# A decoder layer: another order of VectorE and ScalarE in a tile of the first attention, other places of the filling products

### Which function is being tuned?

```python
# x (16,128,256), ctx (16,128,256), mask (16,1,256); f32
x = x + attn(layernorm(x))           # einsum over positions l (16), causal, 16 heads of 16
x = x + xattn(layernorm(x), ctx, mask, mask)
x = x + ffn(layernorm(x))

def attn(x, weight_qkv, weight_out):         # x is (l, n, e)
    q, k, v = split(einsum('lne,fe->lnf', x, weight_qkv)); q = q * 16 ** -0.5
    attn = softmax(where(causal, einsum('lnhd,mnhd->nhlm', q, k), -inf))
    return einsum('lne,fe->lnf', einsum('nhlm,mnhd->lnhd', attn, v), weight_out)

def xattn(target, source, target_mask, source_mask, Wq, bq, Wk, bk, Wv, bv):  # (b, 128, t)
    q, k, v = Wq @ target + bq, Wk @ source + bk, Wv @ source + bv    # 16 heads of 8
    dot = einsum('bhdt,bhds->bhts', q, k) / sqrt(8)
    dot = mask * dot - (1 - mask) * 1e6
    return einsum('bhts,bhds->bhdt', softmax(dot) * mask, v)

def ffn(x, ...):                             # 256 -> 704 -> 256, int weights, (w - 128) * scale
    return qlinear(silu(qlinear(x, wq_gate)) * qlinear(x, wq_up), wq_down)
```

### Which lines change?

In the first stage VectorE does the sum, its statistics and the short steps of both norms before the first row maximum, and the four row maxima follow each other with one copy between. ScalarE copies q between the exponentials of group 2, no longer in group 1. The sum no longer waits for the copy of v, and the copy of v waits for the sum. GpSimd's work on mask and weights comes one tile later. In the second stage the filling products in slots 2, 3, 5, 6, 7 and 9 go; others are added behind the first v product, behind the k product of batch 2 and at the start of the kernel. The norm of batch 2 moves from slot 3 to slot -13.

```diff
--- before.py
+++ after.py
@@ -401,8 +401,9 @@
                 for _ in range(products):
                     mm(bank[7][:, 0:width], pad[:, 0:P], pad[:, 0:width], start=True, stop=True)
 
+            pe.wait_ge(sem("consts_set"), 1)
+            keep_busy(2, 256)
             pe.wait_ge(sem("ident_loaded"), 16)
-            pe.wait_ge(sem("consts_set"), 1)
 
             def stage1(at):
                 c, a, b, y = at
@@ -419,6 +420,8 @@
                     for h in range(EH):
                         last = nc.tensor.transpose(bank[0][:, h * P:(h + 1) * P], xn1[c[1]][:, h * P:(h + 1) * P], ident[:])
                     last.then_inc(sem("xt_full"), 1)
+                    if n == 0:
+                        keep_busy(1, 256)
 
                 def scores():
 
@@ -612,9 +615,6 @@
                             if kt == 1:
                                 last.then_inc(sem("t_full"), 1)
 
-                if t in (2, 3, 5, 6, 7, 9):
-                    keep_busy(1, 256)
-
                 n = due(t, 32)
                 if n is not None:
                     down(n, 1)
@@ -630,6 +630,8 @@
                     for kt in range(2):
                         last = mm(bank[6][:, kt * P:(kt + 1) * P], c_in[n % RING][:, kt * P:(kt + 1) * P], wv2[:], start=True, stop=True)
                     last.then_inc(sem("v_full"), 1)
+                    if n == 0:
+                        keep_busy(3, 512)
 
                 n = due(t, 33)
                 if n is not None:
@@ -688,6 +690,8 @@
                     keep_busy(1, 512)
                 elif m == 1:
                     keep_busy(3, 512)
+                elif m == 2:
+                    keep_busy(1, 512)
                 elif n in (0, 1):
                     keep_busy(4, 512)
 
@@ -745,7 +749,7 @@
                     act.wait_ge(sem("max1_done"), 4 * n + g + 1)
                     at_least(act, sem("pt1_full"), 4 * n + g - 3)
                     for h in range(4):
-                        if h == 2 and g == 1 and a:
+                        if h == 2 and g == 2 and a:
                             q_copied()
                         head = 8 * (h // 2) + 2 * g + h % 2
                         last = nc.scalar.activation(prob1[g][:, h, :], bank[2 + g][:, h * P:(h + 1) * P], ACT.Exp,
@@ -780,7 +784,7 @@
                     if n == 0:
                         act.wait_ge(sem("consts_set"), 1)
                     if y:
-                        act.wait_ge(sem("y1_full"), number(y) + 1)
+                        act.wait_ge(sem("y1_ready"), number(y) + 1)
                     act.wait_ge(sem("v1_full"), n + 1)
                     at_least(act, sem("pv1_done"), n - RING + 1)
                     for odd in range(2):
@@ -941,8 +945,6 @@
 
                     yn, yr = number(y), y[1]
                     dve.wait_ge(sem("y1_full"), yn + 1)
-                    if a:
-                        dve.wait_ge(sem("v1_set"), number(a) + 1)
                     dve.wait_ge(sem(f"x_loaded{yn % X_RING}"), 16 * (yn // X_RING + 1))
                     at_least(dve, sem(f"y_placed{yr}"), 16 * y[0])
                     v.tensor_tensor(y1[yr][:], bank[1][:, E:2 * E], x_tile[yn % X_RING][:], ALU.add).then_inc(sem("y1_ready"), 1)
@@ -952,10 +954,13 @@
                     dve.wait_ge(sem("y1_ready"), yn + 1)
                     v.bn_stats(stats2[:, yn, :], y1[y[1]][:]).then_inc(sem("stats2_set"), 1)
 
-                def moments():
+                def mean():
                     yn = number(y)
                     dve.wait_ge(sem("stats2_set"), yn + 1)
                     v.bn_aggr(mv2[:, yn, :], stats2[:, yn, :]).then_inc(sem("mv2_set"), 1)
+
+                def variance():
+                    yn = number(y)
                     dve.wait_ge(sem("mv2_set"), yn + 1)
                     v.tensor_scalar(mv2[:, yn, 1:2], mv2[:, yn, 1:2], EPS, None, ALU.add).then_inc(sem("var2_set"), 1)
 
@@ -985,34 +990,34 @@
                     ln1_stats(ahead)
                 if b:
                     turned_out(1)
+                if y:
+                    summed()
+                    stats()
+                if b:
                     bn, br = number(b), b[1]
                     dve.wait_ge(sem("prob1_ready"), 4 * bn + 4)
                     at_least(dve, sem("r1_full"), bn - RING + 1)
                     v.reciprocal(rden1_s[:], den1[br][:]).then_inc(sem("rden1_s_set"), 1)
+                if y:
+                    mean()
+                if b:
                     dve.wait_ge(sem("rden1_s_set"), bn + 1)
                     v.tensor_reduce(rden1[br].rearrange("p c (h d) -> p (c h) d", d=DH1),
                                     rden1_s[:].unsqueeze(2).unsqueeze(3).broadcast_to([P, HEADS, DH1, 1]),
                                     AX_X, ALU.max).then_inc(sem("rden1_set"), 1)
+                if ahead:
+                    ln1_mean(ahead)
+                if y:
+                    variance()
+                if ahead:
+                    ln1_var(ahead)
                 if a:
                     row_max(0)
                 if b:
                     turned_out(3)
                 if a:
-                    row_max(1)
-                if y:
-                    summed()
-                if a:
-                    row_max(2)
-                if y:
-                    stats()
-                if ahead:
-                    ln1_mean(ahead)
-                if a:
-                    row_max(3)
-                if ahead:
-                    ln1_var(ahead)
-                if y:
-                    moments()
+                    for g in range(1, 4):
+                        row_max(g)
 
             laid_out(4, TILES, stage1)
             dve.wait_ge(sem("w2_loaded"), 16 * 8)
@@ -1250,18 +1255,18 @@
             def stage1(at):
                 c, _, _, y = at
                 n = number(c) if c else None
-                if n == 1:
+                if n == 2:
                     mask_parts()
-                elif n == 2:
+                elif n == 3:
                     mask_terms(0)
-                elif n == 3:
+                elif n == 4:
                     mask_terms(1)
-                elif n in (4, 5):
-                    rows_filled((q_dram, k_dram)[n - 4], n - 4)
-                elif n in (6, 7, 8):
-                    shifted(n - 6)
-                elif n in (9, 10, 11):
-                    scaled(n - 9)
+                elif n in (5, 6):
+                    rows_filled((q_dram, k_dram)[n - 5], n - 5)
+                elif n in (7, 8, 9):
+                    shifted(n - 7)
+                elif n in (10, 11, 12):
+                    scaled(n - 10)
                 if n and n + 1 < TILES:
                     ln1(n + 1)
                 if y:
@@ -1299,10 +1304,11 @@
                     pool.wait_ge(sem("k_mid_set"), n + 1)
                     g.tensor_tensor(k6[:, 4, :], kr[:], k6[:, 3, :], ALU.subtract).then_inc(sem("k_lo_set"), 1)
 
-                n = due(t, -13)
-                if n is not None and n >= 2:
+                n = 2 if t == -13 else due(t, -13)
+                if n is not None and (n > 2 or t == -13):
                     r = n % RING
                     if n == 2:
+                        pool.wait_ge(sem("xn2_set"), 2)
                         for q in range(RING):
                             pool.wait_ge(sem(f"y_placed{q}"), 16 * len(range(q, TILES, RING)))
                         pool.wait_ge(sem("ln2_placed"), 16 * TILES)
```

### Where does the old version spend its time?

One profiled execution on the slowest core, in us unless ns is written; L12 is line 12 of the kernel. 1 busy time (PEld: TensorE's weight loads), 2 busy tenths in 40 slices (PEclk: granted clock), 3 DMA queues, 4 the chain that ended last, 5 costly groups with the idle time before them and its releaser, 6 DMA issues.

```text
span 559.5 us, 12905 instructions
## 1 busy us (share of the span) xinstructions
PE 500.5 (89%) x4773; PEld 340.3 (61%) x4773; DVE 394.4 (70%) x710; ACT 344.7 (62%) x1042; POOL 198.4 (35%) x263
## 2 busy tenths in 40 slices
PE   4698888988986969769999999999999999999897
PEld 3486666766764434335666666666656666655676
DVE  4477676776776357567878897887887888776342
ACT  1577768767776224665766776676676776566621
POOL 3657657451120143133523523533452452111110
PEclk9899999999999965797999999999999999999999
DMA  5705411121031366367467447556745744610210
GB/s 155 229 4 112 96 31 29 20 37 23 12 55 42 100 154 172 79 170 189 101 164 181 127 138 184 135 137 165 188 110 146 194 106 125 143 60 30 86 57 19
DMA packets 68926, 60.20 MB, mean 108 GB/s; under 512 B 8128, under 2 KB 63232, under 8 KB 68864
## 3 DMA queue, kind: packets, MB, share of 16 engines
q1 hardware_dynamic: 68128, 57.29, 40.1%
q0 software_dynamic: 736, 2.10, 1.6%
HBM read 31.83 MB, written 25.17 MB: 102 GB/s over the span
## 4 chain that ended last, share of the span: by engine, by line
PE 40%; DMA 12%; DVE 4%; ACT 4%; issue 3%; SPq 2%; POOL 2%; ACTq 0%; DVEq 0%; POOLq 0%
PE bank L553 11%; PE bank L539 8%; PE bank L569 6%; DMA o_dram<-ints 6%; PE score L585 4%; PE bank L610 4%; DMA small<-o_dram 4%; DMA k_dram<-small 1%; ACT wide L835 1%; PE bank L678 1%; PE bank L631 1%; DVE small L1052 1%; POOL small L1300 1%; PE bank L402 1%; PE bank L686 1%
## 5 line engine op out<-in xcount | busy, mean ns | idle before, releaser
L835 ACT ACTIVATE wide<-bank 128x512 f32<-128x512 f32 x256 | 139.1, 597 | 53.9 <-PE bank L610 52.7
L1092 DVE TENSOR_REDUCE nmax<-score 128x4 f32<-128x1024 f32 x128 | 154.7, 1217 | 14.4 <-PE score L585 13.8
L539 PE MATMUL bank<-wide,va 128*16 128x256 f32 x1024 | 67.0, 392 | 4.3 <-DVE small L1109 1.2
L610 PE MATMUL bank<-qs,turned 56*128 56x256 bf16 x512 | 53.9, 278 | 3.8 <-ACT wide L835 3.2
L553 PE MATMUL bank<-small,w_gate 128*128 128x128 f32 x352 | 50.4, 286 | 5.2 <-DVE mid L1032 2.9
L585 PE MATMUL score<-turned,qs 56*128 56x256 bf16 x512 | 53.9, 292 | 0.9 <-DMA qs<-q_dram 0.7
L553 PEld LDWEIGHTS bank<-small,w_gate 128*128 128x128 f32 x352 | 42.6, 191 | 15.6 <-ACT small L824 6.7
L1029 DVE SCALAR_TENSOR_TENSOR small<-small,bank 128x256 f32<-128x256 f32 x44 | 18.3, 416 | 45.0 <-ACT small L804 45.0
L553 PE MATMUL bank<-small,w_up 128*128 128x128 f32 x352 | 47.9, 279 | 0.0
L569 PE MATMUL bank<-w_down,mid 128*128 128x256 f32 x168 | 46.4, 398 | 1.3 <-DVE mid L1032 1.2
L751 ACT ACTIVATE small<-score,nmax 128x128 f32<-128x128 f32 x128 | 45.7, 370 | 1.6 <-DVE nmax L938 1.6
(11 more groups left out here) (148 smaller groups left out, 1005.2 us busy)
## 6 DMA issues: line engine op xcount, KB each, us to landing
o_dram<-ints SPq DMA_DIRECT2D x15, 512.0 KB, 5.5
turned<-k_dram SPq DMA_DIRECT2D x32, 224.0 KB
qs<-q_dram SPq DMA_DIRECT2D x32, 224.0 KB
k_dram<-small SPq DMA_DIRECT2D x16, 384.0 KB, 3.7
q_dram<-small SPq DMA_DIRECT2D x16, 384.0 KB, 3.4
small<-o_dram SPq DMA_DIRECT2D x32, 128.0 KB, 2.9
wide<-in_x SPq DMA_DIRECT2D x16, 128.0 KB
x_all<-small SPq DMA_DIRECT2D x16, 128.0 KB
```

The lines of the kernel that those rows point to most:

```text
L539: last = mm(bank[6][32 * g:32 * g + 2 * DH2, s * E:(s + 1) * E], va[n % RING][:, kt, 8 * s + 4 * quad + g, :], prob2[quad][:, g, s, kt * E ...
L610: last = mm(bank[4 + s][:, kt * E:(kt + 1) * E], ks[r][rows, k, kt * P:(kt + 1) * P], qs[r][rows, k, :], start=True, stop=True)
L835: nc.scalar.activation(prob2[quad][:, k % 4, s, :], bank[4 + s][:], ACT.Exp).then_inc(sem("prob2_ready"), 1)
L1092: v.tensor_reduce(nmax2[r].rearrange("p (s k a) -> p k s a", s=2, k=SLOTS)[:, k], score[k % 2].rearrange("p s (a t) -> p s a t", a=2), AX_ ...
```

### How fast was the old version?

| what | before |
|---|---|
| median of 3 runs | 557.4 us (557.28 to 558.59) |
| profiled execution | 561.33 us, span 559.5 us |
| PE, DVE, ACT, POOL busy in the span | 500.5, 394.4, 344.7, 198.4 us |
| one tile of the first stage (the same line seen again) | 10.2 us |
| in it VectorE's sum L948, statistics L953 | 0.41, 0.42 us |
| L905, L910, L958, L960 | 0.17, 0.14, 0.17, 0.15 us |
| a reduction over a bank L938, a copy L966 | 0.69, 0.68 us |
| reduction of a slot in the second stage, L1092 | 1.22 us |
| granted clock, 25 to 30 us | 0.56 |
| granted clock, 200 to 230 us | 0.50 |
| granted clock, 230 to 235 and 235 to 250 us | 0.93, 1.00 |

### What was expected?

A loop of waits sets the first stage's 10.2 us tile, with TensorE's own work the next limit; savings of 15 + 4.5 + 4 + 1 = 24.5 us led to 533 us, range 526 to 543 us.

### Did it help?

The edit saved 5.3% of the run time.

The changed kernel takes 529.1 us, the median of four runs (525.81 to 531.21), beside 558.0 us of the kernel before on the same chip. The ratio is 0.9467, with a 95% interval of 0.9407 to 0.9528: 28.9 us less.

What follows compares the result with a forecast made beforehand.

Steps and rivals of the forecast that it cites:

- the steady tiles: First stage: removing ScalarE's 2.07 us wait before the q copy saves 1.2 us a tile, some 12.5 times, 15 us.
- the start: Start of the kernel: TensorE's 3.77 us wait for tile 2 goes, with much of the low clock behind it: 4.5 us.
- the first scores of the second stage: Second stage: of 5.7 us in filling products and a norm wait some 4 are won, plus 1 us from the clock.
- the tile at 9.0 us: First stage: a steady tile falls from 10.2 to 9.0 us, TensorE's own work of close to 8.9 us being next limit.
- 1 us more from the clock: Second stage: added products fill TensorE's idle 2.89 us before the k product; if the clock holds a while, 1 us more.
- a clock that without filling products stays at half well into the full batches: Second stage: half clock well past 230 us, full batches each up to 20 us longer, 562 us; slower given 0.04.

### Why the total was right and two of its terms were not

The forecast was 533 us with 526 to 543 as its range; 529.1 us were measured. Its sum had 15 us for the steady tiles, 4.5 us for the start and 5 us for the first scores of the second stage.

**The main cause.** The new order on VectorE and ScalarE in the first stage made the kernel faster. Put alone into the kernel before, it gave 534.0 us beside 560.1 and a tile of 8.24 us in place of 10.2. Before, VectorE reached k_wide, the masked copy of k for which ScalarE waits before it copies q, only after row maxima mixed with the sum and its statistics, ScalarE stood 2.07 us a tile before the copy of q, and the exponentials behind it and the next scores came later by that. The prediction named this wait and it was the right one. It also takes both halves: VectorE's order alone left 1.0 us of the wait and a tile of 9.13 us, the later copy of q alone 0.7 us and 8.96 us.

**The term that was too small: the tile at 9.0 us.** The forecast took TensorE's busy time, 8.93 us of a tile, as the next limit. The limit was TensorE, but at 8.24 us. (No product in such a tile waits; one weight load still stands 0.33 us for a reduction of VectorE, and whether the tile could go below 8.24 us was not tried.) The busy time had waits inside it, as the timeline of TensorE before shows, and behind it the same steps in the changed kernel:

```profile
41.73 1.13 PE L495 MATMUL score<-mid,turned 128*128 128x256 f32 x4
43.93 0.66 PE L457 MATMUL score<-ident,small 128*128 128x128 f32 x4 [1.07 <-ACT small L751]
...
46.14 0.39 PE L433 MATMUL bank<-bias_rows,one_hot 32*128 32x512 bf16 x1
46.72 0.38 PE L433 MATMUL bank<-bias_rows,one_hot 32*128 32x512 bf16 x1 [0.20 <-ACT small L751]
...
47.90 0.44 PE L521 MATMUL bank<-ident,small 128*128 128x128 f32 x2
```
```profile
35.14 1.13 PE L498 MATMUL score<-mid,turned 128*128 128x256 f32 x4
36.10 0.60 PE L460 MATMUL score<-ident,small 128*128 128x128 f32 x4
...
38.16 0.39 PE L436 MATMUL score<-bias_rows,one_hot 32*128 32x512 bf16 x2
...
39.35 0.44 PE L524 MATMUL bank<-ident,small 128*128 128x128 f32 x2
```

Before, from the v product (L495) to the next transpose are 2.20 us, of which only 1.07 are called idle; in the changed kernel, with nothing to wait for, the same step takes 36.10 - 35.14 = 0.96 us. So 1.24 us were to be had there. From the first mask product (L433, 46.14) to L521 are 1.76 us, since the last bank's mask product waited for the last exponentials; in the changed kernel the step takes 39.35 - 38.16 = 1.19 us. These two make 1.81 of the 1.97 us. The bar of a matmul runs on past the moment at which the next starts: the v product's is 1.13 us long, and the next product starts after 0.96. Where the engine waits, such a tail counts as busy. The Trainium skill, "Perfetto Trace Analysis", section "Identifying the Most-Contended Engine", says that TensorE's matmul busy share is not a good measure of how close a kernel is to its limit, and names the share of the weight loads beside one other measure. This trace agrees: the busy time fell from 8.93 to 8.24 us for the same products, and the weight loads stayed at 7.0 us. The page's reason, that pipelined products look smaller in the trace, is not what is seen here: the busy time of the waiting engine was too large. Twelve tiles of 1.97 us are 23.6 us, and the last tiles of the stage gave 2.1 more, where 15 us were forecast.

**The start.** TensorE waited 3.77 us for the norm of tile 2, which stood behind the mask terms on GpSimd, and ran at a granted clock of 0.56 from 25 to 30 us. The forecast gave 4.5 us. With GpSimd's work one tile later and nothing else changed, the second stage began 6.2 us sooner and the kernel took 552.0 us beside 560.1. In the changed kernel tile 3 is transposed 35.61 - 29.60 = 6.0 us sooner. The mechanism held, the size was low by about 1.5 us.

**The term that did not come: 5 us in the first scores.** Four filling products of about 1.15 us and a wait of 1.10 us for the norm of batch 2 lay on TensorE's chain ahead of slot 7. Of these 5.7 us some 4 were to be won, with 1 us more from the clock. The products and the wait did go, and slot 7, counted from the beginning of the stage, began 3.8 us sooner. Slot 8, the first that reads the k rows of batch 1, then waited 5.25 us for their load. With the edits to the filling products and the norm of batch 2 alone, the kernel took 560.8 us beside 560.1, a ratio of 0.9997 to 1.005, and slot 8 waited 5.40 us. The step that failed is that the forecast took VectorE's reductions, 1.22 us a slot, as the only limit behind TensorE. The load of the k rows was another: SyncE issues it behind a q load that waits for a store of 4.2 us, and it takes 5.7 us to land. Before, that chain was hidden behind the filling products. With the load issued nine slots earlier, in the changed kernel, the wait fell to 1.71 us, slot 8 began 3.7 us sooner, and the time was 526.0 us.

**The clock.** Before, TensorE stood idle for 2.89 us ahead of the k product of batch 2, and from 200 us on the clock was at half. The added products filled that time, and the grant was 1.00 to 171 us, some 4 us past the k product. It then fell all the same: from 171.1 to 176.1 us TensorE was busy 3.35 of 5 us at a mean grant of 0.74, and the next 5 us, more than half of them the wait before slot 8, were at 0.50. The Trainium skill, "TensorE: Matmul & The Clock Gate", section "What's actually happening", says that the throttled state is the default and activity releases it. These two traces agree, with 0.50 behind the idle time and 1.00 behind the same time filled. What was feared, a clock that without filling products stays at half well into the full batches, did not come: from 211 us on the grant was 1.00.

**The total.** The term of the steady tiles was 10.7 us too small, that of the start 1.5 us too small and that of the first scores 5 us too large. They partly cancelled, so that the total came as near as it did is in part luck. The traces give 25.7 + 6.0 = 31.7 us for the first two and nothing for the third, where the medians lie 28.9 us apart; runs of the changed kernel alone lie up to 5.4 us apart. The three parts of the change, each put alone into the kernel before, gave the ratios 0.9538 (order), 0.9873 (GpSimd) and 1.0023 (filling products and norm). Their product is 0.944, within the interval of the whole, 0.9407 to 0.9528. The first two without the third were not run, so whether the third costs something beside them stays open.

From the beginning of the second stage to the end the two profiled executions differ by 376.7 - 372.9 = 3.8 us. That is no gain of the change: kernels with the second stage untouched had 372.6 us (VectorE's order alone) to 376.7 us (the kernel before) for it. The difference goes with the clock of the stage's first 90 us: it had a mean grant of 0.87 in the changed kernel (372.9 us), 0.87 with GpSimd's work later alone (372.7 us) and 0.85 with VectorE's order alone (372.6 us), but 0.79 in the kernel before (376.7 us), 0.79 with the whole new order alone (376.3 us) and 0.83 with the later copy of q alone (376.2 us). Why the clock stays low for longer in one execution than in another was not settled.

### What carries over to other kernels?

When a wait that is repeated in every tile goes, take the next limit from the starts of TensorE's instructions in places where nothing waits, not from its busy time: the busy time of a waiting engine still holds parts of the waits. Here the shortest start-to-start time of each step in the trace of before adds up to an estimate of 8.6 us a tile, nearer to 8.24 than 9.0 was; no tile there had all steps free of waits. An engine copy can stand later among its neighbours as long as its own reader has slack, and an early producer and a late reader are worth trying together. Before counting removed filler as won, look at when each buffer that the following step reads was issued and landed; a transfer queued behind a wait for another one can hold the same point in place.

### What did the runs show of the hardware?

TensorE was reported busy for 8.93 us and for 8.24 us with the same products at the same granted clock of 1.00, so at least 0.7 us of its busy time in a tile was not work. On SyncE's queue a load whose data had been ready for some time was still issued late. With nothing ahead of it the load of the k rows of batch 1 was issued 3.65 us after their store (169.04 and 172.69 us); in the changed kernel, behind a q load that waited for a store, 8.92 us after it (168.01 and 176.93 us). Products of a tile of zeros kept the granted clock up: in the changed kernel it stayed at 1.00 through the time that they filled, and in the kernel before, where TensorE stood idle for 2.89 us in that place, it was at 0.50 from 200 us on.
